# Block sums of h made in the output pass instead of in the gate/up pass, with another order of the seven products

## The chip, the cores and the metric

One Trainium2 chip, 8 cores. Each core runs the same program on two of 16 sequences, 2 x 2048 tokens of width 1024. The metric is device time in microseconds of the slowest core.

## The reference

```python
def ln(x): m = mean(x, -1); v = var(x, -1); return (x - m) / sqrt(v + 1e-5)

x = x + attn(ln(x))        # attn: h0 = ln(x) * g + b of its own input
#   q, k, v = h0 @ Wq.T + bq, h0 @ Wk.T + bk, h0 @ Wv.T + bv     (16 heads of 64)
#   q = softmax(q, head width); k = softmax(k, tokens)
#   att = k^T v (64 x 64 per head);  y = q att;  attn = its input + y
x = x + ffn(ln(x))
#   gate, up = t @ (wg/127).T, t @ (wu/127).T    (int weights, 3072 x 1024)
#   ffn = (silu(gate) * up) @ (wd/127).T
```

## The kernel before

The core passes over its tokens five times: K, then V (with the k^T v sums and the preparation of the int weights), then Q (exponentials), then gate/up, then the output product. Each of Q, K and V takes three bf16 matmuls for one fp32 product (high and low halves). Gate/up and the output product use Strassen's scheme: seven block products in the order `SEQ` instead of eight, on sums of blocks. Tokens go in 4 blocks of 1024, hidden units in 12 pairs; per pair, gate and then up make seven products of 8 matmuls each, and their blocks are combined by ScalarE copies, GpSimd and VectorE. During a block, small "steps" of other work are called after each product: y, its normalization and the seven token sums (`nx`) of the next block; for the first block they run in the Q pass. After each pair seven high/low tiles of h (sums or plain blocks) are made and stored, to be loaded in the output pass, 16 groups of seven products of 24 matmuls each. Each engine takes its instructions in the order of the program, SyncE issues most DMAs in that order too.

Of the kernel before, what the change touches and what calls it, by code (L numbers as in the profile page):

```python
# [5 lines left out]
F32 = mybir.dt.float32  # L6
# [28 lines left out]
SEQ = (3, 2, 1, 5, 4, 7, 6)  # L35
# [94 lines left out]
def build():  # L130
# [24 lines left out]
    s_g = scratch("s_g", [NCH // 2, 7, 128, NPAIR, 256], BF16)  # L155
# [8 lines left out]
    def A(name, shape, dt, kb):  # L164
# [51 lines left out]
    nx = [A(f"nx{i}", [128, 4, 2, 4, 128], BF16, 160.5 + 8 * i if i < 4 else 84.5 + 8 * (i - 4))  # L216
          for i in range(7)]
    ring = [A(f"ring{i}", [128, 7, 4, 128], BF16, kb) for i, kb in enumerate((108.5, 198.5, 52.5, 59.5))]
    hf = A("hf", [128, 9, 512], F32, 66.5)
    ho = A("ho", [128, 7, 4, 2, 128], BF16, 128.5)  # L220
    ps = A("ps", [128, 2, 3, 512], F32, 142.5)
    gt = [A(f"gt{i}", [128, 512], F32, kb) for i, kb in enumerate((124.5, 126.5, 154.5, 156.5))]

    wdn = [A(f"wdn{i}", [128, NPAIR, 512], BF16, kb)
           for i, kb in enumerate((16.5, 28.5, 40.5, 160.5, 172.5, 84.5, 96.5))]
    hring = [A(f"hr{i}", [128, NPAIR, 2, 128], BF16, kb)
             for i, kb in enumerate((108.5, 198.5, 116.5, 52.5, 58.5, 64.5, 70.5))]
    h1 = [A(f"h1{i}", [128, 2, D], F32, kb) for i, kb in enumerate((184.5, 76.5))]
    ost = A("ost", [128, 4, 512], F32, 128.5)
# [85 lines left out]
    def normal(src, scale, shift, j, *after):  # L315

        t, hl = tbuf[j], hlbuf[j]
        a = act(lambda e: e.activation(out=t, in_=src, func=AF.Identity, bias=shift, scale=scale),
                *after, tfree[j])
        b = dve(lambda e: e.tensor_copy(out=hl[:, 0], in_=t), a, hlfree[j])  # L320
        d = dve(lambda e: e.tensor_sub(out=hl[:, 1], in0=t, in1=hl[:, 0]), b)
        tfree[j] = [d]
        return a, d
# [123 lines left out]


    sready = {}
    nready = {}  # L450
    xts = Slots(8)
    xstore = {}
    xready = {}
    kfree = [[], []]
    kstore = {}
# [84 lines left out]
    for c in range(NCH):  # L540
# [36 lines left out]
    kls = Slots(3)  # L577
    for i in range(3):
        kls.free[i] = []
    klk = {}  # L580
# [7 lines left out]

    def load_k(c):
        i = c % 3  # L590
        klk[c] = P.dma("sync", f"kl{i}", kl[:, i, :], s_k[c * 128:(c + 1) * 128, :], kstore[c], kls.free[i])

    def load_xt(n, c):
        i = n % 8
        xready[c] = [P.dma("sync", f"xl{i}", xt[:, i].rearrange("p v a b -> p (v a b)"), s_xT[c],
                           xstore[c], xts.free[i])]
# [57 lines left out]
    for c in range(4):  # L654
        load_xt(32 + c, c)
    for c in range(2):
        load_k(c)
# [6 lines left out]
    for c in range(NCH):  # L664
# [56 lines left out]
    nlow = {}  # L721

# [93 lines left out]
    def y_product(b, j, n):  # L816
# [3 lines left out]
        if n > 1:  # L820
            k = n - 2
            nstore[(b, k, j)] = P.dma("sync", f"npr{k % 2}", s_n[b, k, j],
                                      npr[:, k % 2].rearrange("p v t -> p (v t)"), nlow[k])
            npfree[k % 2] = [nstore[(b, k, j)]]
        if 0 < n < 8:
            k = n - 1
            whole, hi, ready = nmade[k]
            nlow[k] = dve(lambda e: e.tensor_sub(out=npr[:, k % 2, 1, :], in0=whole, in1=npr[:, k % 2, 0, :]),  # L828
                          hi, ready, npfree[k % 2])
            nsfree[k % 2] = [nlow[k], hi]  # L830
            nbfree = [nlow[k], hi]
        if n < 7:
# [9 lines left out]
            hi = act(lambda e: e.copy(npr[:, i, 0, :], src), ready, npfree[i])  # L842
            nmade[n] = (src, hi, ready)

    def y_steps(b):

        out = []
        for n, c in enumerate(yorder[8 * b:8 * b + 8]):
# [8 lines left out]
            def norm(c=c, nxt=nxt):  # L857
                y_norm(c)
                if nxt is not None:
                    y_base(nxt)  # L860
            out += [begin, lambda c=c: y_part(c, 1), lambda c=c: y_part(c, 2), lambda c=c: y_sum(c),
                    lambda c=c: y_var(c), lambda c=c: y_root(c), lambda c=c: y_scale(c), norm,
                    lambda c=c: y_turn(c), lambda c=c: y_blocks(c)]
            if n % 2 == 1:
                out += [lambda j=n // 2, m=m: y_product(b, j, m) for m in range(9)]
# [25 lines left out]
    nxfree = [[vend, wbs.free] for _ in range(7)]  # L891
    nxld = {}

    def load_nx(b, n):
        nxld[(b, n)] = P.dma("sync", f"nx{n}", nx[n].rearrange("p j v a t -> p j (v a t)"),
                             s_n[b, n].transpose([1, 0, 2]), [nstore[(b, n, j)] for j in range(4)], nxfree[n])
# [9 lines left out]
    load_q_block(0)  # L906
# [30 lines left out]
    rfree[3] = [qlast]  # L937
    load_ring(0)
# [9 lines left out]
    nset = [0]  # L948

    def strassen(pairs_of, after_of, use12, use21, use11, use22, step):  # L950


        k = nset[0] % 2
        nset[0] += 1
# [3 lines left out]
        for m in SEQ:  # L958
# [20 lines left out]
            elif m == 5:  # L979
                p_read = use12(i, t)  # L980
            elif m == 4:
# [5 lines left out]
            elif m == 7:  # L987
                c = dve(lambda e, i=i: e.tensor_add(out=s2, in0=pb[i], in1=s2), t, b)
                pfree[i] = [c]
                u11 = use11(s2, c)  # L990
            else:
                c = dve(lambda e, i=i: e.tensor_add(out=s1, in0=pb[i], in1=s1), t, both)
                pfree[i] = [c]
                u22 = use22(s1, c)
# [5 lines left out]
    def hidden_sums(b, p, htok):  # L1000

        made, low = {}, {}
        reads = {q: [] for q in range(4)}

        def total(k):
            m = SEQ[k]
            if m in ASUM:
                x, y, op = ASUM[m]
                x, y = hblock[x], hblock[y]
                q = 4 + list(ASUM).index(m)  # L1010
                ready = pool(lambda e: e.tensor_tensor(out=hf[:, q, :], in0=hf[:, x, :], in1=hf[:, y, :],  # L1011
                                                       op=op), htok[x], htok[y], hffree[q])
                reads[x].append(ready)
                reads[y].append(ready)
            else:
                q = hblock[APLAIN[m]]
                ready = htok[q]
            made[k] = (q, hf[:, q, :].rearrange("p (j t) -> p j t", t=128), ready)

        def high(k):  # L1020
            q, src, ready = made[k]
            low[k] = act(lambda e: e.copy(ho[:, k, :, 0, :], src), ready, hofree[k])  # L1022

        def rest(k):
            q, src, ready = made[k]
            lo = dve(lambda e: e.tensor_sub(out=ho[:, k, :, 1, :], in0=src, in1=ho[:, k, :, 0, :]),  # L1026
                     low[k], ready, hofree[k])
            low[k] = lo
            if q >= 4:
                hffree[q] = [lo]  # L1030
            else:
                reads[q].append(lo)
                hffree[q] = reads[q]

        def store(k):
            gstore[(b, p, k)] = P.dma("sync", f"ho{k}", s_g[4 * b:4 * b + 4, k, :, p, :].transpose([1, 0, 2]),
                                      ho[:, k].rearrange("p j v t -> p j (v t)"), low[k])
            hofree[k] = [gstore[(b, p, k)]]

        def step(i):  # L1040
            for k, f in ((i - 3, store), (i - 2, rest), (i - 1, high), (i, total)):
                if 0 <= k < 7:
                    f(k)
            if i == 9:
                for q in range(4):
                    hffree[q] = reads[q]
        return [lambda: None] + [lambda i=i: step(i) for i in range(10)]

    pending = []
    hffree = [[] for _ in range(9)]  # L1050
    hofree = [[] for _ in range(7)]
    gtfree = [[qfree], [qfree], [qfree], [qfree]]
    gstore = {}
    lastmm = [None]
    wdl = {}
    hld = {}
    hrfree = [[] for _ in range(7)]

# [4 lines left out]
    def load_hr(n):  # L1063
        j, k = divmod(n, 7)
        hld[n] = P.dma("sync", f"hr{n % 7}", hring[n % 7].rearrange("p a v t -> p (a v t)"),
                       s_g[j, k].rearrange("p a b -> p (a b)"),
                       [gstore[(j // 4, p, k)] for p in range(NPAIR)], hrfree[n % 7])

    for b in range(NSB):
        fill = Steps(y_steps(b + 1), 150) if b + 1 < NSB else None  # L1070
        if b == NSB - 1:
            yend = [nsfree, npfree, nbfree, tyfree, ytfree, rbfree, qcs.free, xs.free]
            for n in range(3):
                load_down(n, yend)
            hrfree[2] = yend
        for p in range(NPAIR):
# [4 lines left out]
            def operands(n):  # L1081
                return lambda m: [(ring[n % 4][:, APLACE[m], k, :], nx[SEQ.index(m)][:, :, v, k, :])
# [37 lines left out]
    hend = [lastmm[0], hffree, hofree, gtfree, psfree]  # L1120
    hrfree[0] = [rfree[0]]
    hrfree[1] = [rfree[1]]
    for i in range(3, 7):
        hrfree[i] = hend


    h1s = Slots(2)
    h1s.free = [hend, hend]
# [117 lines left out]
```

How the kernel before makes its waits and increments, by code:

```python
        def run(e, eng):  # L89
            passed = {}
            own = self.SIGNAL.get(eng)
            for after, fn, h, by in self.queue[eng]:
                for name, val in after:
                    if (eng == "tensor" and name == own) or passed.get(name, 0) >= val:
                        continue
                    e.wait_ge(self.handle[name], val)
                    passed[name] = val
                inst = fn(e)
                if h is not None:
                    inst.then_inc(h, by)
```

## Time and profile before

| what | before |
|---|---|
| median time of 3 runs | 3293.43 us (3291.84 to 3308.75) |
| the profiled execution: its time, its span on the slowest core | 3291.46 us, 3289.6 us |
| spans of the 8 cores | 3244.7 to 3289.6 us |
| granted TensorE clock, slowest core | 0.965 |
| TensorE matmul busy | 3007.1 us (91%) |
| VectorE / ScalarE / GpSimd busy | 1558.1 / 917.0 / 898.9 us |
| ten windows of 110 us, 1320 to 2420 us: TensorE busy | 969.3 of 1100 us, mean clock 0.953 |
| DMA | 604.85 MB, mean 184 GB/s |

A share of busy time is an average over passes with different limits. Busy time of TensorE is stretched where its clock is below 1, so a hole and a lower clock are counted apart. Waits are of the slowest core, put down to the semaphore that came last.

### The profile page before, as it was taken

How to read it: one execution, taken by the hardware profiler on the slowest of the kernel's cores; microseconds unless marked ns; L12 is line 12 of the kernel's file. 1: busy time of each engine (PE TensorE's matmuls, PEld its weight loads, DVE VectorE, ACT ScalarE, POOL GpSimd, SP SyncE). 2: the span in 40 equal slices, each digit the busy share in tenths (PEclk: the TensorE clock that was granted, in tenths of full speed). 3: DMA queues.
4: the chain of work that ended last, by engine and by line, in shares of the span. 5: the costliest groups of instructions: out<-in, count | busy, mean ns of one | idle time of the engine just before them, and what ended most of it. 6: DMA issues, size and time to landing. Idle time of an engine off the chain costs nothing.

```text
span 3289.6 us, 43815 instructions; the slowest of 8 cores (3244.7 to 3289.6 us)
## 1 busy us (share of the span) xinstructions
PE 3007.1 (91%) x14538; PEld 1443.5 (44%) x14538; DVE 1558.1 (47%) x2413; ACT 917.0 (28%) x1419; POOL 898.9 (27%) x698
## 2 busy tenths in 40 slices
PE   5899989999689998898889888899899979999999
PEld 2444445555344444444334444444344434444444
DVE  5766635333102223777667675677656641111111
ACT  2222111000013333455354453454334320000000
POOL 0000012222011112454344454455445540000000
PEclk8999989999899999999899999999999989999999
DMA  4543369777534447555665567655674558677664
GB/s 136 175 149 140 120 195 245 193 213 183 161 132 136 156 140 241 177 186 178 197 205 178 179 195 234 179 176 175 196 242 146 158 157 304 203 208 221 204 204 137
DMA packets 352703, 604.85 MB, mean 184 GB/s; under 512 B 20288, under 2 KB 235856, under 8 KB 351584
## 3 DMA queue, kind: packets, MB, share of 16 engines
q1 hardware_dynamic: 332640, 532.76, 52.2%
q0 software_dynamic: 19552, 69.28, 7.4%
q8 instruction: 119, 1.95, 0.2%
q14 instruction: 104, 0.85, 0.1%
q10 hardware_dynamic: 288, 0.01, 0.0%
HBM read 386.48 MB, written 234.36 MB: 189 GB/s over the span
## 4 chain that ended last, share of the span: by engine, by line
PE 69%; DVE 9%; DMA 7%; issue 6%; ACT 4%; SPq 3%; POOL 1%; DVEq 0%; ACTq 0%; POOLq 0%
PE pb L247 67%; SPq L85 3%; DMA nx<-s_n 2%; DMA s_n<-npr 2%; DVE ho L1026 1%; DVE nsum L838 1%; ACT ho L1022 1%; PE pb L799 1%; POOL hf L1011 1%; DVE npr L828 1%; DMA hr<-s_g 1%; DMA wb<-wd 1%; DMA s_wd<-wb 1%; PE pb L331 1%; DVE ps L982 1%
## 5 line engine op out<-in xcount | busy, mean ns | idle before, releaser
L247 PE MATMUL pb<-nx,ring 128*128 128x512 bf16 x5376 | 1220.3, 387 | 111.9 <-ACT ps L972 59.4
L247 PEld LDWEIGHTS pb<-nx,ring 128*128 128x128 bf16 x5376 | 529.8, 99 | 763.6 <-issue 181.2
L247 PE MATMUL pb<-w,xt 128*128 128x512 bf16 x3072 | 687.0, 384 | 30.2 <-DVE xt L338 17.6
L247 PE MATMUL pb<-wdn,hr 128*128 128x512 bf16 x2688 | 583.9, 381 | 21.5 <-DMA hr<-s_g 21.5
L247 PEld LDWEIGHTS pb<-w,xt 128*128 128x128 bf16 x3072 | 301.3, 99 | 389.6 <-issue 52.8
L1026 DVE TENSOR_TENSOR ho<-hf,ho 128x512 bf16<-128x512 f32 x336 | 363.5, 1085 | 181.6 <-ACT ho L1022 178.6
L975 POOL TENSOR_TENSOR ps<-ps 128x512 f32<-128x512 f32 x112 | 149.5, 1335 | 1086.9 <-ACT ps L974 1086.9
L247 PEld LDWEIGHTS pb<-wdn,hr 128*128 128x128 bf16 x2688 | 263.7, 98 | 341.7 <-issue 27.1
L247 PE MATMUL pb<-xt,w 128*128 128x512 bf16 x1536 | 345.7, 387 | 22.8 <-DMA xt<-s_xT 22.8
L1011 POOL TENSOR_TENSOR hf<-hf 128x512 f32<-128x512 f32 x240 | 361.8, 1537 | 5.9 <-DVE hf L1091 5.9
L247 PEld LDWEIGHTS pb<-xt,w 128*128 128x128 bf16 x1536 | 153.1, 100 | 207.5 <-issue 37.1
L972 ACT COPY ps<-pb 128x512 f32<-128x512 f32 x112 | 65.0, 580 | 626.0 <-PE pb L247 626.0
L1022 ACT CAST ho<-hf 128x512 bf16<-128x512 f32 x336 | 206.4, 614 | 51.0 <-POOL hf L1011 42.2
L978 POOL TENSOR_TENSOR ps<-ps 128x512 f32<-128x512 f32 x112 | 151.8, 1355 | 138.8 <-ACT ps L977 128.9
L1164 DVE SCALAR_TENSOR_TENSOR ost<-pb,h 128x512 f32<-128x512 f32 x32 | 22.1, 692 | 338.6 <-PE pb L247 292.3
L751 DVE RECIPROCAL rq<-pb 128x6 f32<-128x6 f32 (+1 forms) x96 | 17.9, 186 | 267.9 <-PE pb L247 267.9
L982 DVE TENSOR_TENSOR ps<-pb,ps 128x512 f32<-128x512 f32 x112 | 77.2, 689 | 141.6 <-PE pb L247 140.0
L608 POOL TENSOR_TENSOR esum<-esum,ek 128x1024 f32<-128x1024 f32 x30 | 70.1, 2337 | 267.2 <-ACT ek L603 267.2
L674 DVE TENSOR_TENSOR vs<-pb,bv_bc 128x512 f32<-128x512 f32 x64 | 44.1, 690 | 192.9 <-PE pb L247 192.9
L85 POOL DMA_DIRECT2D s_qT<-qs x64 | 34.7, 542 | 361.9 <-ACT qs L924 277.3
L603 ACT ACTIVATE ek<-kl 128x1024 f32<-128x1024 f32 x32 | 33.7, 1056 | 329.0 <-DVE kl L601 329.0
L924 ACT ACTIVATE qs<-pb,bq_col 128x512 f32<-128x512 f32 x64 | 43.9, 686 | 255.7 <-PE pb L247 255.6
(98 smaller groups left out, 2305.2 us busy)
## 6 DMA issues: line engine op xcount, KB each, us to landing
ring<-s_wgu SPq DMA_DIRECT2D x96, 896.0 KB, 5.9
s_g<-ho SPq DMA_DIRECT2D x336, 256.0 KB, 3.9
hr<-s_g SPq DMA_DIRECT2D x112, 768.0 KB, 5.9
x<-x SPq DMA_DIRECT2D x64, 512.0 KB, 4.8
xt<-s_xT SPq DMA_DIRECT2D x64, 512.0 KB, 7.1
s_n<-npr SPq DMA_DIRECT2D x112, 256.0 KB, 2.4
nx<-s_n SPq DMA_DIRECT2D x28, 1024.0 KB, 13.8
s_wgu<-wb SPq DMA_DIRECT2D x24, 896.0 KB, 4.7
```

What stands on the lines that cost most here:

```text
L85: self.queue[eng].append((_flat(after), lambda e: e.dma_start(out=out, in_=in_), h, 16))
L247: return P.op("tensor", lambda e: e.matmul(out, lhsT, rhs, start=start, stop=stop, skip_group_check=True), *after, signal=signal)
L608: estok = pool(lambda e: e.tensor_add(out=esum, in0=esum, in1=ek[:, j, :]), b, estok)
L674: m = dve(lambda e, pi=pi, hs=hs, c=c: e.tensor_add(out=vs[:, c % 2, hs], in0=pb[pi], in1=bv_bc[:, hs]), tok, c_bv, vfree[c % 2])
L924: m = act(lambda e, pi=pi, i=i, k=k: e.activation(out=qs[:, i, :], in_=pb[pi], func=AF.Exp, bias=bq_col[:, k:k + 1]), tok, c_bq, qfree[i])
L972: kept[r] = act(lambda e, i=i: e.copy(s3, pb[i]), t, free)
L975: diff = pool(lambda e: e.tensor_sub(out=s3, in0=s3, in1=s2), kept["P"], kept["Q"])
L978: both = pool(lambda e: e.tensor_add(out=s1, in0=s1, in1=s3), kept["R"], diff)
L982: a = dve(lambda e, i=i: e.tensor_add(out=s2, in0=pb[i], in1=s3), t, diff)
L1011: ready = pool(lambda e: e.tensor_tensor(out=hf[:, q, :], in0=hf[:, x, :], in1=hf[:, y, :], op=op), htok[x], htok[y], hffree[q])
L1022: low[k] = act(lambda e: e.copy(ho[:, k, :, 0, :], src), ready, hofree[k])
L1026: lo = dve(lambda e: e.tensor_sub(out=ho[:, k, :, 1, :], in0=src, in1=ho[:, k, :, 0, :]), low[k], ready, hofree[k])
```

## The change

The seven high/low tiles of h are no longer made in the gate/up pass. There only the four fp32 blocks of h are stored. The output pass loads the four blocks of a group, and VectorE (sums, low halves) and ScalarE (high halves) make the seven tiles, the sums six products and the low halves five products ahead. The tiles of the first five products are made during the last pairs of gate/up. The sixth product comes third in `SEQ`, in all uses. Token sums have ten buffers in place of seven. In the steps, sum, high half, low half and store of a token sum each come one step apart, and a blank step follows `y_sum`. The first four tiles of V and of Q are loaded in the last chunks of the pass before. In the K pass one cast goes from VectorE to ScalarE. In the output pass one of the two sets of partial sums is used, and h1 has one buffer per half. Addresses of buffers move accordingly.

```diff
-SEQ = (3, 2, 1, 5, 4, 7, 6)
+SEQ = (3, 2, 6, 1, 5, 4, 7)
...
-    s_g = scratch("s_g", [NCH // 2, 7, 128, NPAIR, 256], BF16)
+    s_g = scratch("s_g", [NCH // 2, 4, 128, NPAIR, 128], F32)
...
-        b = dve(lambda e: e.tensor_copy(out=hl[:, 0], in_=t), a, hlfree[j])
-        d = dve(lambda e: e.tensor_sub(out=hl[:, 1], in0=t, in1=hl[:, 0]), b)
+        b = act(lambda e: e.copy(hl[:, 0], t), a, hlfree[j])
+        d = dve(lambda e: e.tensor_sub(out=hl[:, 1], in0=t, in1=hl[:, 0]), b, hlfree[j])
...
+        if c >= NCH - 4:
+            load_xt(32 + c - NCH + 4, c - NCH + 4)
+    load_k(0)
+    load_k(1)
...
+        if c >= NCH - 4:
+            load_xt(64 + c - NCH + 4, c - NCH + 4)
...
-        if n > 1:
+        if n > 2:
+            nstore[(b, n - 3, j)] = P.dma("sync", f"npr{(n - 3) % 2}", s_n[b, n - 3, j],
+                                          npr[:, (n - 3) % 2].rearrange("p v t -> p (v t)"), nlow[n - 3])
+            npfree[(n - 3) % 2] = [nstore[(b, n - 3, j)]]
+        if 1 < n < 9:
             k = n - 2
-            nstore[(b, k, j)] = P.dma("sync", f"npr{k % 2}", s_n[b, k, j],
-                                      npr[:, k % 2].rearrange("p v t -> p (v t)"), nlow[k])
-            npfree[k % 2] = [nstore[(b, k, j)]]
+            whole, ready = nmade[k]
+            nlow[k] = dve(lambda e: e.tensor_sub(out=npr[:, k % 2, 1, :], in0=whole, in1=npr[:, k % 2, 0, :]),
+                          nhigh[k], ready, npfree[k % 2])
+            nsfree[k % 2] = [nlow[k], nhigh[k]]
+            nbfree = [nlow[k], nhigh[k]]
         if 0 < n < 8:
-            k = n - 1
-            whole, hi, ready = nmade[k]
-            nlow[k] = dve(lambda e: e.tensor_sub(out=npr[:, k % 2, 1, :], in0=whole, in1=npr[:, k % 2, 0, :]),
-                          hi, ready, npfree[k % 2])
-            nsfree[k % 2] = [nlow[k], hi]
-            nbfree = [nlow[k], hi]
+            h = (n - 1) % 2
+            part, made = nmade[n - 1]
+            nhigh[n - 1] = act(lambda e: e.copy(npr[:, h, 0, :], part), made, npfree[h])
         if n < 7:
             m, i = SEQ[n], n % 2
...
-            hi = act(lambda e: e.copy(npr[:, i, 0, :], src), ready, npfree[i])
-            nmade[n] = (src, hi, ready)
+            nmade[n] = (src, ready)
...
+                    lambda: None, lambda c=c: y_var(c), lambda c=c: y_root(c), lambda c=c: y_scale(c), norm,
...
+                out += [lambda j=n // 2, m=m: y_product(b, j, m) for m in range(10)]
...
+    nxfree = [[vend, wbs.free] for _ in range(7)] + [[], [], []]
...
+        i = (7 * b + n) % 10
+        nxld[(b, n)] = P.dma("sync", f"nx{i}", nx[i].rearrange("p j v a t -> p j (v a t)"),
+                             s_n[b, n].transpose([1, 0, 2]), [nstore[(b, n, j)] for j in range(4)], nxfree[i])
...
             elif m == 5:
                 p_read = use12(i, t)
+                c = dve(lambda e, i=bank["T"]: e.tensor_add(out=s1, in0=pb[i], in1=s1), tok[6], both)
+                pfree[bank["T"]] = [c]
+                u22 = use22(s1, c)
...
-            else:
-                c = dve(lambda e, i=i: e.tensor_add(out=s1, in0=pb[i], in1=s1), t, both)
-                pfree[i] = [c]
-                u22 = use22(s1, c)
...
-    def hidden_sums(b, p, htok):
-
-        made, low = {}, {}
-        reads = {q: [] for q in range(4)}
-
-        def total(k):
-            m = SEQ[k]
-            if m in ASUM:
...
+    def store_hidden(b, p, q, tok):
+        gstore[(b, q)] = P.dma("sync", f"hf{q}", s_g[4 * b:4 * b + 4, q, :, p, :].transpose([1, 0, 2]),
+                               hf[:, q, :].rearrange("p (j t) -> p j t", t=128), tok)
+        hffree[q] = [gstore[(b, q)]]
...
+    def load_hb(j, x):
+        q = hblock[x]
+        hbl[(j, x)] = P.dma("sync", f"hb{q}", hb[:, q].rearrange("p a t -> p (a t)"),
+                            s_g[j, q].rearrange("p a t -> p (a t)"), gstore[(j // 4, q)], hbfree[q])
...
+    def hidden_total(n):
         j, k = divmod(n, 7)
...
+        m = SEQ[k]
+        if m in ASUM:
+            x, y, op = ASUM[m]
+            src = hsum[n % 2]
+            ready = dve(lambda e: e.tensor_tensor(out=src, in0=hb[:, hblock[x]], in1=hb[:, hblock[y]], op=op),
+                        hbl[(j, x)], hbl[(j, y)], hsfree[n % 2])
+            used = (x, y)
+        else:
+            x = APLAIN[m]
+            src = hb[:, hblock[x]]
+            ready = hbl[(j, x)]
+            used = (x,)
+        hi = act(lambda e: e.copy(hring[n % 7][:, :, 0, :], src), ready, hrfree[n % 7])
+        hmade[n] = (src, ready, hi, used)
+
+    def hidden_rest(n):
+        j, k = divmod(n, 7)
+        src, ready, hi, used = hmade[n]
+        lo = dve(lambda e: e.tensor_sub(out=hring[n % 7][:, :, 1, :], in0=src, in1=hring[n % 7][:, :, 0, :]),
+                 hi, ready, hrfree[n % 7])
+        hready[n] = lo
+        if SEQ[k] in ASUM:
+            hsfree[n % 2] = [lo]
+        for x in hblock:
+            if x in used:
+                hbfree[hblock[x]] = [lo, ready, hi]
+            if hlast[x] == k and j + 1 < NCH // 2:
+                load_hb(j + 1, x)
...
+                k = SEQ.index(m)
                 if p == NPAIR - 1 and step.u == 1:
-                    nxfree[SEQ.index(m)] = [t]
-                    if b + 1 < NSB:
-                        load_nx(b + 1, SEQ.index(m))
+                    nxfree[(7 * b + k) % 10] = [t]
+                    if 3 <= k + 3 < 7 and b + 1 < NSB:
+                        load_nx(b + 1, k + 3)
+                    if b == NSB - 1 and k in (1, 2, 4, 5):
+                        load_down({1: 1, 2: 2, 4: 3, 5: 4}[k], nxfree[(7 * b + k - 1) % 10],
+                                  nxfree[(7 * b + k) % 10])
+                if p == NPAIR - 2 and step.u == 1 and k < 3 and b + 1 < NSB:
+                    load_nx(b + 1, k)
+                if b == NSB - 1 and step.u == 1 and p >= NPAIR - 5 and k in (2, 5):
+                    n = p - (NPAIR - 5)
+                    if n == 4:
+                        hrfree[4] = rfree[1]
+                    (hidden_total if k == 2 else hidden_rest)(n)
...
+            if n + 6 < NHS:
+                hidden_total(n + 6)
+            if n + 5 < NHS:
+                hidden_rest(n + 5)
+
+        strassen(1, lambda m, j=j: [(hring[SEQ.index(m)][:, p, v, :], wdn[SEQ.index(m)][:, p, :])
+                                    for p in range(NPAIR) for v in range(2)],
```

## Rows read from the trace of the kernel before

**Rows 1.** Waits of TensorE, whole span: us in total, times, longest us.
```profile
PE pb L247 <- ACT ps L972: 59.4, 20, 7.2
PE pb L247 <- DMA nx<-s_n: 33.7, 21, 2.9
PE pb L247 <- DMA xt<-s_xT: 33.3, 2, 22.8
...
PE pb L247 <- DMA hr<-s_g: 21.5, 2, 19.5
```

**Rows 2.** Windows, one in gate/up, one in the output pass, clock before DMA.
```profile
1650.00:1760.00 110.00, 95.01 (x443) 45.75 (x444) 76.45 (x111) 55.84 (x90) 49.25 (x34) 0.94 0.65 200
...
2860.00:2970.00 110.00, 110.00 (x512) 49.83 (x511) 16.31 (x24) 5.26 (x9) 8.79 (x7) 1.00 0.70 211
```
After the window's length come busy us (and instructions) of TensorE, its weight loads, VectorE, ScalarE and GpSimd, the granted clock, the DMA share and GB/s.

**Rows 3.** VectorE groups by shape: count, busy us, mean ns, idle before.
```profile
L1026 DVE TENSOR_TENSOR ho<-hf,ho 128x512 bf16<-128x512 f32 x336 | 363.5, 1085 | 181.6 <-ACT ho L1022 178.6 <-ACT ps L972 1.2 <-ACT ps L977 0.7
...
L601 DVE TENSOR_TENSOR kl<-kl,m_bc 128x1024 f32<-128x1024 f32 x32 | 38.9, 1216 | 18.1 <-DMA kl<-s_k 18.1
```

More of the change, by code:

```diff
@@ L214, in build @@
     qs = A("qs", [128, 3, 512], F32, 192.5)
-    nx = [A(f"nx{i}", [128, 4, 2, 4, 128], BF16, 160.5 + 8 * i if i < 4 else 84.5 + 8 * (i - 4))
-          for i in range(7)]
+    nx = [A(f"nx{i}", [128, 4, 2, 4, 128], BF16, kb) for i, kb in
+          enumerate((160.5, 168.5, 176.5, 184.5, 84.5, 92.5, 100.5, 66.5, 74.5, 128.5))]
     ring = [A(f"ring{i}", [128, 7, 4, 128], BF16, kb) for i, kb in enumerate((108.5, 198.5, 52.5, 59.5))]
[L219 to L222, printed above, removed]
-    wdn = [A(f"wdn{i}", [128, NPAIR, 512], BF16, kb)
[L225 to L229, printed above, removed]
+    hf = A("hf", [128, 4, 512], F32, 136.5)
+    ps = A("ps", [128, 2, 3, 512], F32, 144.5)
+    gt = [A(f"gt{i}", [128, 512], F32, kb) for i, kb in enumerate((124.5, 126.5, 156.5, 158.5))]
+    hb = A("hb", [128, 4, NPAIR, 128], F32, 16.5)
+    hsum = [A(f"hsum{i}", [128, NPAIR, 128], F32, kb) for i, kb in enumerate((192.5, 160.5))]
+    hring = [A(f"hr{i}", [128, NPAIR, 2, 128], BF16, kb)
+             for i, kb in enumerate((8, 116.5, 128.5, 74.5, 198.5, 108.5, 66.5))]
+    wdn = [A(f"wdn{i}", [128, NPAIR, 512], BF16, kb)
+           for i, kb in enumerate((40.5, 168.5, 180.5, 84.5, 96.5, 52.5, 136.5))]
+    h1 = [A(f"h1{i}", [128, D], F32, kb) for i, kb in enumerate((80.5, 124.5))]
+    ost = [A(f"ost{i}", [128, 512], F32, kb) for i, kb in enumerate((134.5, 166.5, 156.5, 158.5))]
     def xbuf(i):
@@ L446, in piece_store @@
         wbs.free[i] = [t]
-    sready = {}
-    nready = {}
     xts = Slots(8)
@@ L453, in build, with load_k, load_xt @@
     xready = {}
+    kls = Slots(3)
+    klk = {}
+    kstore = {}
+    def load_k(c):
+        i = c % 3
+        klk[c] = P.dma("sync", f"kl{i}", kl[:, i, :], s_k[c * 128:(c + 1) * 128, :], kstore[c], kls.free[i])
+    def load_xt(n, c):
+        i = n % 8
+        xready[c] = [P.dma("sync", f"xl{i}", xt[:, i].rearrange("p v a b -> p (v a b)"), s_xT[c],
+                           xstore[c], xts.free[i])]
+    sready = {}
+    nready = {}
     kfree = [[], []]
-    kstore = {}
     mready = {}
@@ L572, in build @@
             max_done(0)
+        if c >= NCH - 4:
+            load_xt(32 + c - NCH + 4, c - NCH + 4)
+    load_k(0)
+    load_k(1)
     max_done(1)
     wfree[0] = [klast]
[L577 to L580, printed above, removed]
     ekfree = [[kstore[NCH - 2], kstore[NCH - 1]], [kstore[NCH - 2], kstore[NCH - 1]]]
@@ L587, in build @@
     attready = {}
[L589 to L596, printed above, removed]
     def exps(c):
@@ L652, in attend_done @@
         attready[s] = out
[L654 to L657, printed above, removed]
     exps(0)
@@ L721, in build @@
     nlow = {}
+    nhigh = {}
     def y_fetch(c):
@@ L861, in y_steps @@
             out += [begin, lambda c=c: y_part(c, 1), lambda c=c: y_part(c, 2), lambda c=c: y_sum(c),
-                    lambda c=c: y_var(c), lambda c=c: y_root(c), lambda c=c: y_scale(c), norm,
+                    lambda: None, lambda c=c: y_var(c), lambda c=c: y_root(c), lambda c=c: y_scale(c), norm,
                     lambda c=c: y_turn(c), lambda c=c: y_blocks(c)]
             if n % 2 == 1:
-                out += [lambda j=n // 2, m=m: y_product(b, j, m) for m in range(9)]
+                out += [lambda j=n // 2, m=m: y_product(b, j, m) for m in range(10)]
         return out
@@ L889, in load_ring @@
                        wgu_st[k], rfree[i])
-    nxfree = [[vend, wbs.free] for _ in range(7)]
+    nxfree = [[vend, wbs.free] for _ in range(7)] + [[], [], []]
     nxld = {}
     def load_nx(b, n):
-        nxld[(b, n)] = P.dma("sync", f"nx{n}", nx[n].rearrange("p j v a t -> p j (v a t)"),
-                             s_n[b, n].transpose([1, 0, 2]), [nstore[(b, n, j)] for j in range(4)], nxfree[n])
+        i = (7 * b + n) % 10
+        nxld[(b, n)] = P.dma("sync", f"nx{i}", nx[i].rearrange("p j v a t -> p j (v a t)"),
+                             s_n[b, n].transpose([1, 0, 2]), [nstore[(b, n, j)] for j in range(4)], nxfree[i])
     qfree = [[klast3] for _ in range(3)]
@@ L904, in load_q_block @@
             load_xt(64 + 4 * b + j, 4 * b + j)
-    load_q_block(0)
     load_q_block(1)
@@ L937, in build @@
     rfree[3] = [qlast]
+    for i in range(7, 10):
+        nxfree[i] = [qlast]
     load_ring(0)
@@ L947, in build, with strassen @@
     psfree = [[qlast, qfree], [qlast, qfree]]
[L948 to L954, printed above, removed]
+    def strassen(k, pairs_of, after_of, use12, use21, use11, use22, step):
         s3, s2, s1 = ps[:, k, 0, :], ps[:, k, 1, :], ps[:, k, 2, :]
@@ L999, in build @@
     hblock = {11: 0, 12: 1, 21: 2, 22: 3}
-    def hidden_sums(b, p, htok):
-        made, low = {}, {}
-        reads = {q: [] for q in range(4)}
-        def total(k):
-            m = SEQ[k]
-            if m in ASUM:
[L1008 to L1047, printed above, removed]
     pending = []
-    hffree = [[] for _ in range(9)]
-    hofree = [[] for _ in range(7)]
+    hffree = [[] for _ in range(4)]
     gtfree = [[qfree], [qfree], [qfree], [qfree]]
@@ L1054, in build @@
     lastmm = [None]
+    def store_hidden(b, p, q, tok):
+        gstore[(b, q)] = P.dma("sync", f"hf{q}", s_g[4 * b:4 * b + 4, q, :, p, :].transpose([1, 0, 2]),
+                               hf[:, q, :].rearrange("p (j t) -> p j t", t=128), tok)
+        hffree[q] = [gstore[(b, q)]]
     wdl = {}
-    hld = {}
+    hbl = {}
+    hbfree = [[] for _ in range(4)]
+    hsfree = [[], []]
     hrfree = [[] for _ in range(7)]
+    hready = {}
+    hmade = {}
+    NHS = 7 * (NCH // 2)
+    hlast = {11: 4, 21: 2, 12: 6, 22: 6}
     def load_down(n, *after):
@@ L1061, in load_down @@
                        s_wd[BPLACE[SEQ[n]]].rearrange("p a b -> p (a b)"), list(wd_st.values()), *after)
-    def load_hr(n):
-        j, k = divmod(n, 7)
-        hld[n] = P.dma("sync", f"hr{n % 7}", hring[n % 7].rearrange("p a v t -> p (a v t)"),
-                       s_g[j, k].rearrange("p a b -> p (a b)"),
-                       [gstore[(j // 4, p, k)] for p in range(NPAIR)], hrfree[n % 7])
+    def load_hb(j, x):
[3 more added lines that the diff above has]
+    def hidden_total(n):
+        j, k = divmod(n, 7)
+        m = SEQ[k]
[25 more added lines that the diff above has]
+                load_hb(j + 1, x)
     for b in range(NSB):
@@ L1072, in build @@
             yend = [nsfree, npfree, nbfree, tyfree, ytfree, rbfree, qcs.free, xs.free]
-            for n in range(3):
-                load_down(n, yend)
-            hrfree[2] = yend
+            for q in range(4):
+                hbfree[q] = yend
+            for i, x in ((0, None), (1, None), (2, 9), (3, 8)):
+                hrfree[i] = [yend, [] if x is None else nxfree[x]]
+            hsfree = [[qfree], nxfree[0]]
+            for x in hblock:
+                load_hb(0, x)
+            load_down(0, yend)
         for p in range(NPAIR):
@@ L1081, in operands @@
             def operands(n):
-                return lambda m: [(ring[n % 4][:, APLACE[m], k, :], nx[SEQ.index(m)][:, :, v, k, :])
+                return lambda m, b=b: [(ring[n % 4][:, APLACE[m], k, :], nx[(7 * b + SEQ.index(m)) % 10][:, :, v, k, :])
                                   for k in range(4) for v in range(2)]
@@ L1098, in step @@
                 lastmm[0] = t
-                if pending:
+                while pending and m != 7:
                     pending.pop(0)()
@@ L1102, in step @@
                     fill()
+                k = SEQ.index(m)
                 if p == NPAIR - 1 and step.u == 1:
-                    nxfree[SEQ.index(m)] = [t]
-                    if b + 1 < NSB:
-                        load_nx(b + 1, SEQ.index(m))
+                    nxfree[(7 * b + k) % 10] = [t]
[11 more added lines that the diff above has]
+                    (hidden_total if k == 2 else hidden_rest)(n)
             for u, use in enumerate((silu, gated)):
                 step.u = u
-                strassen(operands(n + u), lambda m, n=n + u: (rld[n], nxld[(b, SEQ.index(m))]),
+                strassen(u, operands(n + u), lambda m, n=n + u: (rld[n], nxld[(b, SEQ.index(m))]),
                          lambda i, t: use(2, t, pb[i]), lambda i, t: use(1, t, pb[i]),
@@ L1116, in build @@
                     load_ring(n + u + 4)
-            pending.extend(hidden_sums(b, p, htok))
+            for q in (2, 3, 1, 0):
+                pending.append(lambda b=b, p=p, q=q, tok=htok[q]: store_hidden(b, p, q, tok))
     while pending:
         pending.pop(0)()
[L1120 to L1128, printed above, removed]
+    hend = [lastmm[0], hffree, gtfree, psfree]
+    hrfree[5] = [rfree[0]]
+    hrfree[6] = [nxfree[7]]
+    h1free = [[hend, nxfree[8]], [hend]]
     h1ld = {}
-    ofree = [hend, hend, hend, hend]
+    ofree = [hend, [hend, nxfree[0]], hend, hend]
     outs = []
     def load_h1(j):
-        i = j % 2
         for h in range(2):
             c = 8 * (j // 4) + 4 * h + j % 4
-            h1ld[(j, h)] = P.dma("sync", f"h1{i}{h}", h1[i][:, h, :], s_h[c * 128:(c + 1) * 128, :],
-                                 hstore[c], h1s.free[i])
-    for n in range(3):
-        load_hr(n)
-    load_down(3, hend)
-    load_hr(3)
-    load_down(4, hend)
-    load_hr(4)
+            h1ld[(j, h)] = P.dma("sync", f"h1{h}", h1[h], s_h[c * 128:(c + 1) * 128, :], hstore[c], h1free[h])
     load_down(5, hend)
-    load_hr(5)
     load_down(6, hend)
-    load_hr(6)
     load_h1(0)
-    load_h1(1)
+    hidden_total(5)
     def store_out(q, c, ws, m):
-        o = P.dma("sync", f"out{q}", out_hbm[c * 128:(c + 1) * 128, ws], ost[:, q, :], m)
+        o = P.dma("sync", f"out{q}", out_hbm[c * 128:(c + 1) * 128, ws], ost[q], m)
         ofree[q] = [o]
@@ L1163, in write @@
             ws = slice(w * 512, (w + 1) * 512)
-            m = dve(lambda e: e.scalar_tensor_tensor(out=ost[:, q, :], in0=src, scalar=QS,
-                                                     in1=h1[j % 2][:, h, ws], op0=OP.mult, op1=OP.add),
-                    t, h1ld[(j, h)], ofree[q])
+            m = dve(lambda e: e.scalar_tensor_tensor(out=ost[q], in0=src, scalar=QS, in1=h1[h][:, ws],
+                                                     op0=OP.mult, op1=OP.add), t, h1ld[(j, h)], ofree[q])
             pending.append(lambda: store_out(q, c, ws, m))
@@ L1173, in step @@
             hrfree[n % 7] = [t]
-            if n + 7 < 7 * (NCH // 2):
-                load_hr(n + 7)
-            while pending and m in (3, 7, 6):
+            while pending and m in (3, 4):
                 pending.pop(0)()
-        strassen(lambda m, j=j: [(hring[SEQ.index(m)][:, p, v, :], wdn[SEQ.index(m)][:, p, :])
-                                 for p in range(NPAIR) for v in range(2)],
-                 lambda m, j=j: (hld[7 * j + SEQ.index(m)], wdl[SEQ.index(m)]),
+            if n + 6 < NHS:
[4 more added lines that the diff above has]
+                                    for p in range(NPAIR) for v in range(2)],
+                 lambda m, j=j: (hready[7 * j + SEQ.index(m)], wdl[SEQ.index(m)]),
                  lambda i, t: write(1, t, pb[i]), lambda i, t: write(2, t, pb[i]),
                  lambda src, t: write(0, t, src), lambda src, t: write(3, t, src), step)
-        h1s.free[j % 2] = last
-        if j + 2 < NCH // 2:
-            load_h1(j + 2)
+        for h in range(2):
+            h1free[h] = last
+        if j + 1 < NCH // 2:
+            load_h1(j + 1)
     while pending:
```

## The prediction

> Where the change acts most, in the gate/up stretch that also makes y and the token sums, TensorE computes and is held for short waits. It is busy 95.01 us of 110 there at a clock of 0.94, while the output pass keeps it busy for all 110 us at 1.00 [rows 2]. The longest waits are for ScalarE's copy of product 3 (L972), 59.4 us, for token sums 33.7, for V and Q tiles 33.3, and 21.5 for the first tiles of the output pass [rows 1].
>
> Removed from gate/up, per pair: five GpSimd sums, seven casts and seven VectorE subtractions of 1085 ns, 336 in all, 363.5 us [rows 3]. ScalarE and VectorE are then behind less often, and with product 6 third in order three products, not two, lie between copy and use. I take back 50 us of the 59.4. Ten buffers start the token sums earlier: 25 of 33.7. Tiles queued ahead: 30 of 33.3. The h blocks for the first output products are loaded and summed before the pass: 12 of 21.5, since the weight tiles still arrive there. Smaller waits in the ten windows from 1320 to 2420 us, about 40 of 130.7 idle us, give 20. That is 137 us. The clock, 0.95 there on average, should rise with fewer holes: I take half of 0.047 x 1100, 25 us, and 10 at the stage seams. 3293 - 172 = 3121.
>
> What is added lies in the output pass. Of its 168 matmuls per token group (36 us at 512 per 110 us) VectorE now works 5.4 us [rows 2]. Twelve operations of 1536 elements come on top; by 1216 ns for 1024 elements [rows 3] each takes about 1.8, together 22 us, so 27 of 36: off the path. ScalarE gets seven casts, and the loads shrink from seven to four tiles of the same size.
>
> The strongest way to slower: if those operations run at the rate of the 1085 ns ones (3.25 us each, 39 us), with about 4 us held for reloaded h blocks, VectorE needs 48 us a group and sets the pass, which costs 16 x 12 = 192 us against 150 gained: 3335 us.
>
> I predict 3120 us, 8 in 10 between 3070 and 3190; faster 0.94, within 0.5% 0.02, slower 0.04.

## The result and the profile after

The changed kernel takes 3148.2 to 3153.6 us against 3291.7 to 3308.8 us before; the ratio is 0.9556, 95% interval 0.9518 to 0.9594. Runs in which the cores of a die show a lower clock and a longer time than the others are left out, here and below, on both sides. The profiled execution took 3153.64 us, its slowest core 3152.1 us (before 3289.6), at a granted clock of 0.979 (before 0.965).

The page after, first part, busy us by engine:

```profile
span 3152.1 us, 41738 instructions; the slowest of 8 cores (3122.2 to 3152.1 us)
...
PE 2977.7 (94%) x14538; PEld 1440.6 (46%) x14538; DVE 1489.2 (47%) x2237; ACT 942.6 (30%) x1227; POOL 541.7 (17%) x458
```

TensorE has the same 14538 matmuls. It is idle for 174 us instead of 282, and busy for 29.4 us less, which fits its higher clock. VectorE as a whole has hardly less to do (1558.1 us before): the work went to another pass.

The passes, read from the timeline of TensorE (first and last matmul of each; a hole is a stretch in which it stands), on the slowest core and as the median of the eight cores:

| stretch | slowest core: before, after, us | difference | median: before, after, us |
|---|---|---|---|
| K pass, to its last matmul | 434.2, 441.0 | +6.8 | 433.6, 440.0 |
| hole K to V | 10.6, 0 | -10.6 | 9.3, 0 |
| V pass | 399.3, 397.0 | -2.3 | 398.1, 398.9 |
| hole V to Q | 22.8, 3.1 | -19.7 | 20.0, 1.0 |
| Q pass | 392.6, 395.2 | +2.6 | 392.7, 389.8 |
| gate/up | 1419.1, 1320.3 | -98.8 | 1414.3, 1306.3 |
| hole before the output pass | 19.5, 0 | -19.5 | 18.7, 0 |
| output pass and end | 591.5, 595.5 | +4.0 | 590.2, 597.9 |

The sum for the slowest cores is -137.5 us, the difference of their spans; the median span fell by 144 us (3282.2 to 3137.9), close to the 146 us of the ratio. Gate/up takes 1394 to 1422 us before and 1298 to 1320 us after. The K pass and the output pass are longer in the median too; the Q pass is not.

Waits of TensorE after, whole span, which answer to the waits shown for the kernel before (us in total, times, longest):

```profile
PE pb L802 <- ACT ty L792: 37.0, 22, 3.5
...
PE pb L248 <- ACT ps L981: 23.8, 12, 6.9
...
PE pb L248 <- ACT ps L978: 19.3, 7, 4.6
PE pb L248 <- DMA qc<-s_qT: 10.3, 1, 10.3
PE pb L248 <- DMA nx<-s_n: 7.0, 5, 2.3
...
PE pb L248 <- DMA xt<-s_xT: 3.1, 1, 3.1
```

L976, L978 and L981 are ScalarE's copies of products 3, 2 and 1 out of TensorE's banks (L972, L974 and L977 in the kernel before); a bank takes a second product only once it is copied. The 59.4 us for the copy of product 3 are gone; token sums fell from 33.7 to 7.0 and V and Q tiles from 33.3 to 3.1. New in front is `ty`, the normalized y that the transposes wait for: 37.0, with 18.2 before.

Two windows after, the same two stretches as before (busy us of TensorE, weight loads, VectorE, ScalarE, GpSimd, then clock, DMA share, GB/s):

```profile
1650.00:1760.00 110.00, 101.63 (x484) 49.04 (x483) 54.81 (x97) 41.63 (x65) 26.36 (x18) 0.97 0.51 157
...
2860.00:2970.00 110.00, 110.00 (x511) 49.86 (x510) 80.72 (x61) 35.31 (x30) 10.31 (x6) 1.00 0.41 144
```

In gate/up 484 matmuls fit where 443 did. In the output pass VectorE is busy 80.7 us of 110, or 26.5 us for each group of 168 matmuls, and TensorE still misses nothing. That pass's new VectorE operations, by shape (count, busy us, mean ns, idle before):

```profile
L1054 DVE TENSOR_TENSOR hr<-hsum,hr 128x1536 bf16<-128x1536 f32 x80 | 156.4, 1955 | 1.3 <-ACT hr L1048 0.3
L1040 DVE TENSOR_TENSOR hsum<-hb 128x1536 f32<-128x1536 f32 x80 | 140.3, 1754 | 142.3 <-DMA hb<-s_g 140.8
...
L1054 DVE TENSOR_TENSOR hr<-hb,hr 128x1536 bf16<-128x1536 f32 x32 | 56.1, 1752 | 0.0
```

They take 1.75 to 1.96 us each for 1536 elements, by their means. VectorE does wait for the reloaded h blocks, 140.8 us in all. The tiles are made five products ahead, and from the second group of seven products on TensorE does not wait. In the first group it does, before the last product (times as in the next section's timelines: start, us busy, and in brackets the idle time before it and its releaser):

```profile
2590.58 1.76 DVE L1040 TENSOR_TENSOR hsum<-hb 128x1536 f32<-128x1536 f32 x1 [24.43 <-DMA hb<-s_g]
...
2592.71 1.47 ACT L1048 CAST hr<-hsum 128x1536 bf16<-128x1536 f32 x1 [20.37 <-DVE hsum L1040]
...
2594.09 0.58 ACT L981 COPY ps<-pb 128x512 f32<-128x512 f32 x1
...
2594.81 2.72 PE L248 MATMUL pb<-wdn,hr 128*128 128x512 bf16 x6 [6.94 <-ACT ps L981]
```

VectorE's sum waits for its block, ScalarE's cast waits for the sum, and the copy of product 1, which stands behind the cast, frees its bank 6.9 us late. Each of the eight cores has this one wait, of 6.8 to 11.0 us. The Trainium skill ("VectorE: DVE Perf Modes", section on the TRN2 errata) gives (N+151)/0.96 ns for an fp32 `tensor_tensor` add. For 1536 elements that is an estimate of 1757 ns, and the trace agrees with a mean of 1754.

### The profile page after: what moved, and what is told of

It is laid out like the page before. It is cut to its first block, busy times and chain, and to the rows that moved or that the text cites. A ratio compares the mean times of both kernels' runs of the same rounds, so it can differ in the third digit from the quotient of the medians.

```text
span 3152.1 us, 41738 instructions; the slowest of 8 cores (3122.2 to 3152.1 us)
## 1 busy us (share of the span) xinstructions
PE 2977.7 (94%) x14538; PEld 1440.6 (46%) x14538; DVE 1489.2 (47%) x2237; ACT 942.6 (30%) x1227; POOL 541.7 (17%) x458
## 4 chain that ended last, share of the span: by engine, by line
PE 76%; DMA 8%; DVE 6%; issue 4%; ACT 3%; SPq 1%; POOL 1%; DVEq 0%; ACTq 0%; POOLq 0%
PE pb L248 74%; DMA s_n<-npr 4%; SPq L85 1%; PE pb L802 1%; DMA s_g<-hf 1%; DVE npr L830 1%; ACT ty L792 1%; PE pb L332 1%; DMA nx<-s_n 1%; DMA wb<-wd 1%; DVE ps L991 0%; DVE ps L995 0%; DVE acc L364 0%; ACT t L319 0%; DVE ps L989 0%
## 5 line engine op out<-in xcount | busy, mean ns | idle before, releaser
L248 PE MATMUL pb<-nx,ring 128*128 128x512 bf16 x5376 | 1199.8, 383 | 45.1 <-ACT ps L978 19.3
L1048 ACT CAST hr<-hsum 128x1536 bf16<-128x1536 f32 x80 | 117.9, 1474 | 305.0 <-DVE hsum L1040 305.0
L1040 DVE TENSOR_TENSOR hsum<-hb 128x1536 f32<-128x1536 f32 x80 | 140.3, 1754 | 142.3 <-DMA hb<-s_g 140.8
L1054 DVE TENSOR_TENSOR hr<-hsum,hr 128x1536 bf16<-128x1536 f32 x80 | 156.4, 1955 | 1.3 <-ACT hr L1048 0.3
L1092 DVE SCALAR_TENSOR_TENSOR hf<-pb,gt 128x512 f32<-128x512 f32 x96 | 66.3, 691 | 187.9 <-PE pb L248 167.3
L976 ACT COPY ps<-pb 128x512 f32<-128x512 f32 x112 | 65.4, 584 | 268.1 <-PE pb L248 256.8
L981 ACT COPY ps<-pb 128x512 f32<-128x512 f32 x112 | 65.5, 585 | 207.9 <-PE pb L248 207.8
```

Source lines behind the costliest of these rows:

```text
L248: return P.op("tensor", lambda e: e.matmul(out, lhsT, rhs, start=start, stop=stop, skip_group_check=True), *after, signal=signal)
L976: kept[r] = act(lambda e, i=i: e.copy(s3, pb[i]), t, free)
L981: kept[r] = act(lambda e, i=i: e.copy(s1, pb[i]), t, free)
L1040: ready = dve(lambda e: e.tensor_tensor(out=src, in0=hb[:, hblock[x]], in1=hb[:, hblock[y]], op=op), hbl[(j, x)], hbl[(j, y)], hsfree[n % 2])
L1048: hi = act(lambda e: e.copy(hring[n % 7][:, :, 0, :], src), ready, hrfree[n % 7])
L1054: lo = dve(lambda e: e.tensor_sub(out=hring[n % 7][:, :, 1, :], in0=src, in1=hring[n % 7][:, :, 0, :]), hi, ready, hrfree[n % 7])
```

## What held TensorE in gate/up before

One hole of 7.06 us in the kernel before, as the timeline shows it. VectorE from 1712 us (start, us busy, engine and line, operation; in brackets, where shown, the idle time before it and its releaser):

```profile
1712.54 0.68 DVE L982 TENSOR_TENSOR ps<-pb,ps 128x512 f32<-128x512 f32 x1
...
1714.00 1.53 DVE L1026 TENSOR_TENSOR ho<-hf,ho 128x512 bf16<-128x512 f32 x1
1715.45 1.75 DVE L828 TENSOR_TENSOR npr<-nb,npr 128x512 bf16<-128x512 f32 x1
...
1717.12 1.75 DVE L838 TENSOR_TENSOR nsum<-nb 128x512 f32<-128x512 f32 x1
...
1718.79 0.68 DVE L988 TENSOR_TENSOR ps<-pb,ps 128x512 f32<-128x512 f32 x1
...
1719.99 0.68 DVE L828 TENSOR_TENSOR npr<-nsum,npr 128x512 bf16<-128x512 f32 x1
```

ScalarE, GpSimd and TensorE in the same stretch of the same kernel:

```profile
1710.34 7.98 POOL L1011 TENSOR_TENSOR hf<-hf 128x512 f32<-128x512 f32 x5
...
1719.01 0.62 ACT L842 CAST npr<-nsum 128x512 bf16<-128x512 f32 x1 [4.32 <-DVE nsum L838]
...
1724.06 0.62 ACT L842 CAST npr<-nsum 128x512 bf16<-128x512 f32 x1 [0.96 <-DVE nsum L838]
1724.59 0.58 ACT L972 COPY ps<-pb 128x512 f32<-128x512 f32 x1
...
1725.31 2.29 PE L247 MATMUL pb<-nx,ring 128*128 128x512 bf16 x5 [7.06 <-ACT ps L972]
```

ScalarE stands 4.32 us in front of a cast whose token sum VectorE has not made. VectorE is busy almost without a gap. Each of its operations with two inputs in SBUF takes 1.5 to 1.75 us while GpSimd makes the five h sums (1710.3 to 1718.3 us), and 0.68 us right after they end; the one at 1712.54, which has an input in PSUM (TensorE's banks), takes 0.68 us beside them. The copy L972, which would free TensorE's bank, is queued behind those casts, because each engine takes its work in program order.

That is one hole. For all 20 waits for L972 the timelines of the same core show what ScalarE did while TensorE stood, 59.4 us in all. It was busy for about 48: 15.0 with casts of h tiles, 11.1 with the copy itself, 10.2 with casts of token sums, 7.1 with the gate's activation, the rest with smaller work. It was idle for about 16, of it 7.8 for stores of token sums and 5.4 for VectorE's sums (neighbouring instructions overlap a little, so the parts add to more than the whole). So at these moments ScalarE is mostly working off a queue in which it is already behind, and the casts of h tiles stand in that queue too. The h work holds TensorE by two ways, a late VectorE and ScalarE's own queue, and nothing here separates their shares.

The Trainium skill ("GPSIMD Engine Reference", section "Specifications") says that GpSimd shares its SBUF interfaces with VectorE, with contention for VectorE instructions that have two SBUF inputs; the trace agrees: 1.75 against 0.68 us, and the operation `ps<-pb,ps`, with one input in PSUM, stays at 0.68.

## The experiments

Gate/up is the first gate/up matmul to the last, median of the eight cores, from the traces. VectorE and clock are of the slowest core in that stretch.

| kernel | gate/up, us | VectorE busy there | PE clock there |
|---|---|---|---|
| before | 1414.3 | 958.8 | 0.96 |
| before, product 6 third | 1423.6 | 930.7 | 0.97 |
| before, no h sums on GpSimd | 1345.5 | 872.6 | 0.99 |
| before, no h casts and subtractions | 1312.3 | 610.5 | 0.99 |
| before, none of the h work | 1300.5 | 591.8 | 0.99 |
| changed kernel | 1306.3 | 597.4 | 0.98 |
| changed, old order in gate/up | 1310.5 | 612.5 | 0.99 |
| changed, old steps | 1299.8 | 606.1 | 0.99 |

### Before, with the new order alone

```diff
-SEQ = (3, 2, 1, 5, 4, 7, 6)
+SEQ = (3, 2, 6, 1, 5, 4, 7)
...
             elif m == 5:
                 p_read = use12(i, t)
+                c = dve(lambda e, i=bank["T"]: e.tensor_add(out=s1, in0=pb[i], in1=s1), tok[6], both)
+                pfree[bank["T"]] = [c]
+                u22 = use22(s1, c)
```

> The kernel before with the sixth product third and nothing else of the change (its sum is taken up at product 5). Theory 'work': TensorE waited 59.4 us for the copy of product 3 because ScalarE stood behind casts that waited for VectorE, whose operations took 1.5 to 1.75 us beside GpSimd's h sums; one product more between copy and use covers only 1.7 us of each of the 20 waits, so 15 to 30 us are won: 3262 to 3278. Theory 'order': the place of product 6 is what frees the copies; 50 to 60 us are won: 3235 to 3245.

Measured: 1.001 times the kernel before, interval 0.9999 to 1.0021; its trace shows these waits of TensorE in gate/up:

```profile
PE pb L799 <- ACT ty L789: 44.3, 19, 4.4
PE pb L247 <- DMA nx<-s_n: 38.0, 20, 4.3
PE pb L247 <- ACT ps L977: 20.2, 8, 3.9
PE pb L247 <- DVE ps L987: 17.1, 12, 3.3
PE pb L247 <- ACT ps L972: 15.4, 9, 2.3
```

Both theories expected a gain and both were wrong. The wait for the copy of product 3 did fall from 59.4 to 15.4 us, and the time came back as waits for `ty` (44.3, 4.2 before in this stretch), for a VectorE sum (17.1) and for the other two copies (28.9 with L974, 13.1 before). One wait was made shorter and the hole moved, while VectorE and ScalarE had as much to do as before.

### Before, without the h work

```diff
-                ready = pool(lambda e: e.tensor_tensor(out=hf[:, q, :], in0=hf[:, x, :], ...
+                ready = [htok[x], htok[y]]
...
-            low[k] = act(lambda e: e.copy(ho[:, k, :, 0, :], src), ready, hofree[k])
+            low[k] = ready
...
-            lo = dve(lambda e: e.tensor_sub(out=ho[:, k, :, 1, :], in0=src, in1=ho[:, k, :, 0, :]),
-                     low[k], ready, hofree[k])
+            low[k] = [ready, ho_set]
...
+    ho_set = pool(lambda e: e.memset(ho, 0.0), qlast)
```

> The kernel before without the operations that make the h tiles: no GpSimd sums, no casts, no VectorE subtractions; the 336 stores stay, from a tile set to zero once, so the values of h do not reach the output pass. Order, steps, buffers and late V and Q tiles stay. Theory 'work': the gate/up pass, 1419 us before, falls by 75 to 95 us, the waits for ScalarE copies fall from 72 to under 25 us, those for token sums (33.7) stay; 3200 to 3220 in all. Theory 'order': without the new order most of these waits stay; 3250 to 3270.

Measured: 3176.5 and 3182.1 us, about 118 us less than the 3297 of the kernel before beside it; gate/up 1300.5 us, 114 less. That is more than the theory "work" expected and rules out "order". Its 336 stores and the loads of the output pass are all still made, so the traffic of the h tiles is not the cause either. Its waits in gate/up:

```profile
PE pb L247 <- DMA nx<-s_n: 29.7, 19, 3.5
PE pb L247 <- ACT ps L974: 11.8, 4, 4.4
PE pb L247 <- ACT ps L977: 11.4, 7, 3.8
PE pb L247 <- ACT ps L972: 9.2, 6, 3.0
```

The three copies cost 32.4 us in place of 72.5 (under 25 was expected). The old order, the old steps and seven token-sum buffers are all still there, and gate/up is as short as in the changed kernel. ScalarE still waits for VectorE's token sums for 93.1 us from 1259 to 2600 us, 124.8 in the kernel before: that wait alone does not tell whether TensorE is held.

### Changed kernel with the old order, and with the old steps

```diff
+SEQ1 = (3, 2, 1, 5, 4, 7, 6)
...
-            m, i = SEQ[n], n % 2
+            m, i = SEQ1[n], n % 2
...
-                strassen(u, operands(n + u), lambda m, n=n + u: (rld[n], nxld[(b, SEQ.index(m))]),
+                strassen(SEQ1, u, operands(n + u), lambda m, n=n + u: (rld[n], nxld[(b, SEQ1.index(m))]),
```

> The changed kernel with the old order 3, 2, 1, 5, 4, 7, 6 in gate/up and in the token sums; the output pass keeps the new one. Theory 'work': 5 to 20 us slower than the changed kernel (3148): 3153 to 3168. Theory 'order': 40 to 60 us slower: 3190 to 3210.

Measured: 3148.0 to 3164.6 us over four runs, 0.9582 of before (0.9555 to 0.9608); gate/up 4 us longer. That is what the theory "work" expected. The interval overlaps that of the full change, 0.9518 to 0.9594, so the some 7 us that the order seems to be worth here are not told from nothing. The three copies cost 43.8 us in gate/up in place of 36.2, and `ty` 13.5 in place of 23.0: the new order shortens one wait and lengthens the other here too.

```diff
-            nhigh[n - 1] = act(lambda e: e.copy(npr[:, h, 0, :], part), made, npfree[h])
...
+            hi = act(lambda e: e.copy(npr[:, i, 0, :], src), ready, npfree[i])
+            nmade[n] = (src, hi, ready)
...
-                    lambda: None, lambda c=c: y_var(c), lambda c=c: y_root(c), lambda c=c: y_scale(c), norm,
+                    lambda c=c: y_var(c), lambda c=c: y_root(c), lambda c=c: y_scale(c), norm,
...
-                out += [lambda j=n // 2, m=m: y_product(b, j, m) for m in range(10)]
+                out += [lambda j=n // 2, m=m: y_product(b, j, m) for m in range(9)]
```

> The changed kernel with the steps of before: high half made in the step of the sum, low half one later, store two later, no blank step after y_sum. Theory A (the steps one apart are part of the gain): ScalarE waits for VectorE's token sums again, 15 to 30 us slower than 3148. Theory B: the spread steps moved ScalarE's wait rather than removed it (for VectorE's sums 124.8 us before, for the store of the token sums 128.2 after), and the remaining 36 us that TensorE waits for copies come from it: within 8 us of 3148, or faster.

Measured: 3140.9 and 3144.2 us, 0.9537 of before (0.9514 to 0.956); gate/up 6.5 us shorter than in the changed kernel. Theory A, a loss of 15 to 30 us, is out. That the old steps are better is not settled, since the intervals overlap. In the changed kernel's trace ScalarE's wait has moved, as theory B says; its waits from 1236 to 2300 us there:

```profile
ACT npr L837 <- DMA s_n<-npr: 128.2, 42, 8.3
...
ACT npr L837 <- DVE nsum L844: 4.1, 7, 1.8
```

Before, the same casts waited 124.8 us for VectorE's sums and 44.8 for the store. With two `npr` buffers and the store issued three steps after the sum, the next cast meets a store that was issued just before it. One such place in the changed kernel, ScalarE's timeline:

```profile
1736.99 0.62 ACT L837 CAST npr<-nb 128x512 bf16<-128x512 f32 x1 [6.96 <-DMA s_n<-npr]
1737.52 0.58 ACT L978 COPY ps<-pb 128x512 f32<-128x512 f32 x1
```

The copy L978 comes right behind the held cast, and TensorE waited 2.46 us for it. This is part of what is left of the waits for copies, 36.2 us in gate/up; with the old steps they are 28.5, and those for `ty` 8.7 in place of 23.0.

### Before, without the sums alone, and without the casts and subtractions alone

```diff
-                ready = pool(lambda e: e.tensor_tensor(out=hf[:, q, :], in0=hf[:, x, :], ...
+                q = x
+                ready = [htok[x], htok[y]]
```

> The kernel before without GpSimd's five h sums of each pair; casts and subtractions stay and read a plain h block in place of a sum, so the sums of h are left out of the result. Theory 'slowing': what held ScalarE and TensorE was that VectorE's operations took 1.5 to 1.75 us instead of 0.68 while GpSimd summed; gate/up (1414 us, median of the cores) falls by 70 to 100 us, the subtractions from 1085 ns to under 800. Theory 'load': it was the number of casts and subtractions in the queues of ScalarE and VectorE; gate/up falls by less than 40 us.

Measured: 3216.8 to 3219.0 us, 0.9758 of before (0.9697 to 0.9818); gate/up 69 us shorter. The subtractions, by shape, 1085 ns in the kernel before:

```profile
L1023 DVE TENSOR_TENSOR ho<-hf,ho 128x512 bf16<-128x512 f32 x336 | 296.2, 885 | 194.6 <-ACT ho L1019 193.7 <-issue 0.2
```

```diff
-            low[k] = act(lambda e: e.copy(ho[:, k, :, 0, :], src), ready, hofree[k])
+            low[k] = ready
...
-            lo = dve(lambda e: e.tensor_sub(out=ho[:, k, :, 1, :], in0=src, in1=ho[:, k, :, 0, :]),
-                     low[k], ready, hofree[k])
+            low[k] = [ready, ho_set]
```

> The kernel before with GpSimd's five h sums kept and the seven casts and seven subtractions of each pair left out; the stores take a tile set to zero once, so no h reaches the output pass. Theory 'slowing': GpSimd goes on slowing the other VectorE operations (token sums at 0.95 us), but far fewer are left; gate/up falls by 50 to 80 us of the 114 that leaving out all three gave. Theory 'load': gate/up falls by 95 to 114 us.

Measured: 3183.1 to 3188.4 us, 0.9656 of before (0.9577 to 0.9735); gate/up 102 us shorter. The token sums of VectorE stay slow beside GpSimd's h sums (846 ns without them):

```profile
L838 DVE TENSOR_TENSOR nsum<-nb 128x512 f32<-128x512 f32 x80 | 79.0, 987 | 34.0 <-ACT nb L810 34.0
```

"Load" holds for the second kernel (102 of 114 us) and misses the first (69 us where it allowed 40); "slowing" is 1 us short of its band there and the subtractions fell only to 885 ns, not under 800. The two parts overlap: 69 and 102 add to far more than 114. Either the neighbour that slows VectorE or over a third of its work (958.8 to 610.5 us) can go, and most of the gain comes. But the second kernel also spares ScalarE 165 us of casts, and in the first those casts no longer wait for GpSimd (31.8 us from 1259 to 2600 us in the kernel before). So these two show that the h work is the cause, not by which engine it reaches TensorE.

## Why the direction was right and the gain 26 us too large

The prediction was 3120 us in a range of 3070 to 3190; the kernel takes 3148 to 3154, 0.9556 of before. It was right in direction, in the main mechanism and in the range. It gave the new order of products a part in the gain that no run found, and it put the copies, the small waits and the clock too high. What each term brought is read from the slowest core of either trace.

**The main cause of the gain is that the h tiles' work left the gate/up pass.** With that work (five GpSimd sums, seven ScalarE casts, seven VectorE subtractions per pair) left out of the kernel before and nothing else touched, gate/up fell from 1414.3 to 1300.5 us (median of the eight cores); in the changed kernel it is 1306.3. The whole kernel fell by about 118 us from this alone, though all its stores and loads stayed. Leaving out the sums alone gave 69 us of gate/up, the casts and subtractions alone 102. This work keeps VectorE and ScalarE behind, and ScalarE's copies, which free TensorE's banks, stand in its queue behind it; how much of the hold is VectorE's lateness and how much ScalarE's own queue stays open. The rest of the gain is at the seams between passes: the holes before V, before Q and before the output pass fell from 10.6, 22.8 and 19.5 us to 0, 3.1 and 0, with one wait of 6.9 us inside the output pass in return.

**Waits for ScalarE's copies: 50 us were forecast, 36 came.** Counting only the copy of product 3, which cost 59.4 us, was the step that was mis-sized. That wait vanished, but the copies of the other two products grew from 13.1 to 36.2 us, so the net is 72.5 to 36.2. Part of what remains is a ScalarE cast that now waits for the store of a token sum (128.2 us from 1236 to 2300 us, 44.8 before) with a copy queued behind it.

**The order of products was given a share that was not found.** The forecast said that three products in place of two between copy and use would help. The new order put alone into the kernel before gave 1.001 of its time (0.9999 to 1.0021): the wait for the copy of product 3 fell from 59.4 to 15.4 us, waits for the normalized y grew from 4.2 to 44.3, and others grew too. With the old order put back into gate/up of the changed kernel, gate/up was 4 us longer, within what the runs can tell. Slack in one wait was worth nothing while the engines that feed all of them were behind.

**Token-sum buffers: the wait fell as forecast, 33.7 to 7.0 us against 25 us expected, but that is not the same as a gain.** The kernel without the h work keeps the seven buffers and 29.7 us of these waits, and its gate/up is 1300.5 us, no longer than the changed one's 1306.3. The ten buffers alone were not tried.

**Smaller waits in gate/up: 20 us were forecast, about 10 came.** Before, they were 34.6 us, 4.2 of it for the normalized y; after, they are 24.8, and 23.0 of it is for the normalized y. The spread steps (high half, low half and store of a token sum one step apart) were no help: with the steps of before put back, gate/up was 6.5 us shorter, the wait for the normalized y 8.7 us, and the kernel took 3140.9 and 3144.2 us, within the measurement of the full change.

**Clock: 35 us were forecast, and 29.4 us of TensorE's busy time went,** with the same number of matmuls; 25.7 us of it in gate/up, where the granted clock rose from 0.96 to 0.98.

**V and Q tiles: 30 us forecast, 30.2 came. First output tiles: 12 forecast; the wait fell from 21.5 to 6.9, that is 14.6, and by 11 in the median of the cores (19.9 to 9.0).** These were single long holes in which TensorE waited for a transfer and for nothing else, and their terms came almost whole.

**The output pass was judged rightly but for its start.** VectorE was forecast at 27 us of 36 per group of seven products and is at 26.5; its sums take 1754 ns where 1.8 us was worked out, the low halves of sums 1955. The named way to slower, all these operations at the slow rate of 3.25 us, did not come: one that ran beside a GpSimd sum took 2.83 us, but GpSimd works only 10 of 110 us in that pass. What the forecast left out is the first group. There VectorE stood 24.4 us for a reloaded block, a cast of ScalarE stood for VectorE, and a copy behind the cast freed its bank late: 6.9 us here, 6.8 to 11.0 on the eight cores. The pass and its end take 4.0 us more on the slowest core, 7.7 in the median.

**What was left out besides:** the K pass ends 6.8 us later (6.4 in the median), and TensorE's waits there add up to 5.9 us more (the first transposes, the turned tiles, the first weights). The part for the turned tiles is the same on every core: 17.6 to 18.0 us in all kernels with the old cast, 20.0 to 20.4 in all with the cast moved from VectorE to ScalarE, and it arises before the V tiles are loaded, so that part is the cast's. The cause of the rest is not shown. The Q pass is 2.6 us longer on the slowest core, 2.3 of it the first load for y, but 2.9 us shorter in the median, so it is not a cost of the change.

So on the slowest cores 137.5 us came of 172. The difference of 34.5 us is 13.7 in the copies, 10.2 in the small waits, 5.6 in the clock and 9.5 in waits that no term held (K pass 6.1, Q's first load 2.3, others 1.1), less 4.5 by which the other terms gave more than forecast. By the ratio of the times it is 146 of 172.

## What to carry to other kernels

When short waits on many different producers add up, find the engines that are late in bursts and take work from them; making one wait more tolerant moved the hole to the next wait here. Work whose result is only stored and loaded again is best done in the pass where its engines have room: here VectorE went from 16 to 81 busy us of 110 in the output pass, and TensorE still missed nothing but once, 6.9 us at the start, where the first reloaded blocks came late. A cast that waits for a store with only two buffers holds everything behind it in its queue. More buffers beside the spread steps would be the next thing to try; no run here has them.

## What the runs showed of the hardware

A VectorE operation of 128x512 fp32 with two SBUF inputs took 0.68 us, and 1.75 us while GpSimd summed fp32 tiles; one with an input in PSUM took 0.68 us beside them too. At 128x1536 it was 1.75 us, and 2.83 us for one that met a GpSimd sum. The mean of the 336 subtractions was 1085 ns with GpSimd's h sums and 885 without. The granted clock of TensorE (1 is 2.4 GHz) in gate/up was 0.96 with 140 us idle before and 0.98 with 67 after, but it did not simply follow the idle time: it was 0.97 with 151 us idle in the kernel with the new order alone, and 0.99 with 73 in the one without the h work.
